# GRU input projections in 256-column pieces: r and z of a block as one piece, n for 128 steps at a time, a slot every second step

### What does this kernel compute?

```python
def cell(h, x):
    gi = x @ W_ih + b_ih
    gh = h @ W_hh + b_hh
    i_r, i_z, i_n = jnp.split(gi, 3, axis=-1)
    h_r, h_z, h_n = jnp.split(gh, 3, axis=-1)
    r = jax.nn.sigmoid(i_r + h_r)
    z = jax.nn.sigmoid(i_z + h_z)
    n = jnp.tanh(i_n + r * h_n)
    h_new = (1.0 - z) * n + z * h
    return (h_new, h_new)
...
x = x + _L0_cond_ref(x, cond_2048, L0_cond_Wq, L0_cond_Wo)
x = x + _L1_cond_ref(cond_2048, x, L1_cond_W_ih, L1_cond_W_hh, L1_cond_b_ih, L1_cond_b_hh)
```

### What does the change do?

An r and z share becomes one of 256 columns for a whole block (before: 128 and 2x64, or 4x64), an n share covers 128 steps (256 columns) instead of 64. One group `f` of a share is issued every second step: r and z in steps 0, 2, 4, 6 of a block, n in steps 9, 11, 13, 15, so that a block's r and z are done in the first half of the block ahead. No share beyond the first ones is computed ahead of the loop. In the loop there are then 60 r and z groups of 256 columns and 16 n groups of 256 columns; before there were 188 r and z groups of 128 or 64 columns and 48 n groups of 128.

```diff
-WHOLE, HALVES = [(0, RZ_PART)], [(0, RZ_PART // 2), (RZ_PART // 2, RZ_PART // 2)]
-
-
-def rz_shares(block, parts):
-    return [("rz", block, RZ_PART * p + at, width) for p, cuts in enumerate(parts) for at, width in cuts]
-
-
-FIRST_SHARES = rz_shares(0, (WHOLE, WHOLE)) + [("n", 0, m, CB) for m in range(KF)]
+N_STEPS = 128
+N_CHUNKS = D // N_STEPS
+RZ_ALL = PARTS * RZ_PART
+FIRST_SHARES = [("rz", 0, 0, RZ_ALL)] + [("n", 0, m, B * N_STEPS) for m in range(KF)]
 SHARES = list(FIRST_SHARES)
-for n in range(1, BLOCKS):
-    chunk, m = (n - 1) // KF + 1, (n - 1) % KF
-    SHARES += rz_shares(n, (WHOLE, HALVES)) + [("n", chunk, m, CB)] if chunk < CHUNKS else rz_shares(n, (HALVES, HALVES))
-AHEAD = len(FIRST_SHARES) + 1
-FILL_AT = dict(enumerate((i, f) for i in range(AHEAD, len(SHARES)) for f in range(KF)))
+FILL_AT = {}
+for block in range(BLOCKS - 1):
+    SHARES.append(("rz", block + 1, 0, RZ_ALL))
+    FILL_AT |= {BLOCK * block + 2 * f: (len(SHARES) - 1, f) for f in range(KF)}
+    chunk, m = block // KF + 1, block % KF
+    if chunk < N_CHUNKS:
+        SHARES.append(("n", chunk, m, B * N_STEPS))
+        FILL_AT |= {BLOCK * block + 2 * KF + 1 + 2 * f: (len(SHARES) - 1, f) for f in range(KF)}
 
 EVACUATE_AT = {t + 1: i for t, (i, f) in FILL_AT.items() if f == KF - 1}
 
-BIAS_AT = {t + 1: SHARES[i][1] for t, i in EVACUATE_AT.items()
-           if SHARES[i][0] == "rz" and SHARES[i][2] + SHARES[i][3] == PARTS * RZ_PART}
+BIAS_AT = {t + 1: SHARES[i][1] for t, i in EVACUATE_AT.items() if SHARES[i][0] == "rz"}
...
-               act.activation(n_pairs[at // PC][:, chunk_steps(n), :, at % PC, 1],
-                               gi_sum[i % 2][:, 0:width].rearrange("p (s b) -> p s b", s=CH), ACT.Identity,
+                act.activation(n_pairs[at // PC][:, N_STEPS * n:N_STEPS * (n + 1), :, at % PC, 1],
+                               gi_sum[i % 2][:, 0:width].rearrange("p (s b) -> p s b", b=B), ACT.Identity,
                                bias=bias_n[:, at:at + 1]).then_inc(gi_made, 1)
...
-        for i in range(len(FIRST_SHARES), AHEAD):
-            evacuate(i)
...
-            if t % CH == 0:
-                dve.wait_ge(gi_made, shares_until("n", t // CH))
+            if t % N_STEPS == 0:
+                dve.wait_ge(gi_made, shares_until("n", t // N_STEPS))
...
-                               xT[:, f, chunk_steps(n), :].rearrange("p s b -> p (s b)"), start=first, stop=last)
+                               xT[:, f, N_STEPS * n:N_STEPS * (n + 1), :].rearrange("p s b -> p (s b)"),
+                               start=first, stop=last)
...
-        for i in range(AHEAD):
+        for i in range(len(FIRST_SHARES)):
             for f in range(KF):
                 input_share(i, f)
```

### Where does the old version spend its time?

The page is one execution under the profiler, slowest core; times in us unless marked ns, Lnnn a source line. Parts: engine busy times, 40 slices in busy tenths (PEclk is TensorE's granted clock), DMA queues, the critical chain, the costliest instruction groups (busy, mean ns, idle before and its releaser), DMA issues.

```text
span 949.0 us, 42709 instructions; the slowest of 8 cores (945.1 to 949.0 us)
## 1 busy us (share of the span) xinstructions
PE 885.0 (93%) x18598; PEld 490.0 (52%) x18598; DVE 494.9 (52%) x2669; ACT 447.8 (47%) x1944; POOL 193.9 (20%) x611
## 2 busy tenths in 40 slices
PE   6598979999999999999999999999999999999997
PEld 2132355555555555555555555555555555555443
DVE  3658355555555555555555555555555555555554
ACT  1245534454444445454444545454544445444443
POOL 2478721111111111111111111111111111111111
PEclk7799989999999999999999999999999999999999
DMA  7785200000000000000000000000000000000000
GB/s 125 120 181 157 101 7 3 8 4 9 3 9 3 9 4 19 4 9 3 7 4 4 8 3 19 4 8 4 9 3 9 3 4 20 3 9 4 9 2 13
DMA packets 15919, 22.01 MB, mean 23 GB/s; under 512 B 1866, under 2 KB 12786, under 8 KB 15732
## 3 DMA queue, kind: packets, MB, share of 16 engines
q1 hardware_dynamic: 15732, 19.29, 9.1%
HBM read 9.78 MB, written 1.05 MB: 11 GB/s over the span
## 4 chain that ended last, share of the span: by engine, by line
PE 60%; DVE 15%; ACT 8%; issue 2%; POOL 0%; DMA 0%; SPq 0%; DVEq 0%; ACTq 0%
PE sums L904 57%; DVE turned_r L843 5%; ACT z_triples L816 4%; DVE states L856 4%; ACT h_triples L819 4%; DVE n_pairs L843 4%; PE gi_sum L885 2%; DVE turned_z L843 2%; POOL rz_rows L755 0%; PE y_turned L897 0%; DMA even_seeds<-rz_rows 0%; PE gi_sum L880 0%; SPq L726 0%; ACT y_rows L799 0%; ACT sums L794 0%
## 5 line engine op out<-in xcount | busy, mean ns | idle before, releaser
L904 PE MATMUL sums<-whh,states 128*2 128x192 f32 x16384 | 728.8, 327 | 36.5 <-DVE states L856 28.8
L904 PEld LDWEIGHTS sums<-whh,states 128*2 128x2 f32 x16384 | 382.0, 85 | 328.7 <-DVE states L856 141.1
L814 ACT ACTIVATE r_pairs<-turned_r 128x4 f32<-128x4 f32 x512 | 90.5, 177 | 372.0 <-DVE turned_r L843 372.0
L843 DVE STREAM_TRANSPOSE turned_r<-sums 128x64 f32<-128x64 f32 x512 | 130.9, 256 | 252.1 <-PE sums L904 252.1
L762 POOL COPY h_triples<-states 128x4 f32<-128x4 f32 x512 | 98.0, 191 | 692.2 <-DVE states L856 692.2
L856 DVE TENSOR_TENSOR_SCAN states<-z_triples,h_triples 128x12 f32<-128x12 f32 x512 | 93.3, 182 | 141.8 <-ACT h_triples L819 141.8
L843 DVE STREAM_TRANSPOSE n_pairs<-sums 128x64 f32<-128x64 f32 x512 | 134.1, 262 | 0.0
L816 ACT ACTIVATE z_triples<-turned_z 128x4 f32<-128x4 f32 x512 | 106.8, 209 | 36.2
L819 ACT ACTIVATE h_triples<-n_pre 128x8 f32<-128x8 f32 x512 | 108.0, 211 | 0.0
L843 DVE STREAM_TRANSPOSE turned_z<-sums 128x64 f32<-128x64 f32 x512 | 106.2, 207 | 0.0
L852 DVE TENSOR_TENSOR_SCAN n_pre<-r_pairs,n_pairs 128x8 f32<-128x8 f32 x512 | 89.5, 175 | 0.0
(11 more groups left out here) (80 smaller groups left out, 264.4 us busy)
## 6 DMA issues: line engine op xcount, KB each, us to landing
wih<-in_wih SPq DMA_DIRECT2D x4, 768.0 KB
whh<-in_whh SPq DMA_DIRECT2D x4, 768.0 KB
keys<-q_hi SPq DMA_DIRECT2D x12, 128.0 KB, 3.6
qrys<-q_hi SPq DMA_DIRECT2D x12, 128.0 KB, 3.7
x_proj<-in_x SPq DMA_DIRECT2D x4, 256.0 KB, 3.6
keys<-q_mid SPq DMA_DIRECT2D x8, 128.0 KB, 4.5
qrys<-q_mid SPq DMA_DIRECT2D x8, 128.0 KB, 4.8
x_res<-in_x SPq DMA_DIRECT2D x2, 512.0 KB, 7.1
```

What stands on the lines that cost most here:

```text
L814: act.activation(r_pairs[p][:, :, :, 1], turned_r[p][:, 0:B, :], ACT.Sigmoid).then_inc(pairs_made[p], 1)
L843: return dve.transpose(out, sums[t % 2][:, p, gate * PC * DK:gate * PC * DK + PC * DK])
L904: mm = pe.matmul(sums[t % 2][DK * j:DK * j + B, p, 0:SUMS], states[:, t, k // PC, :, k % PC, 2], whh[:, k, j, p, :], start=False, stop=(k ...
```

### How long did it take before?

| What | Value |
|---|---|
| Time, median of 3 runs | 948.95 us (948.3 to 949.99) |
| Profiled execution, span of its slowest core | 949.0 us |
| Spans of the 8 cores | 945.1 to 949.0 us |
| Mean granted TensorE clock of the cores | 0.980 to 0.987 |
| TensorE matmuls busy | 885.0 us (93%) |
| of these the recurrence, `sums<-whh,states` | 728.8 us, 16384 instructions |
| r and z pieces in and ahead of the loop, `gi_sum<-wih,xT` | 63.5 us, 1600 instructions |
| n pieces, `gi_sum<-xT,wih` | 27.3 us, 128 instructions |
| VectorE, ScalarE, GpSimd busy | 494.9, 447.8, 193.9 us |

### What was predicted before the run?

The prediction took 256 serial GRU steps of 3.13 us, each a loop of state, matmuls, VectorE and ScalarE, as the bound. It summed 948.95 + 2.7 (n pieces) - 0.3 (y) to about 951.4 us, range 946.5 to 956.5.

### What happened to the run time?

About level: a run takes 0.35% more time than it did.

The changed kernel takes 952.11 us (median of 16 runs), the kernel before 949.25 us in 16 runs beside it: a ratio of 1.0035, 95% interval 1.0022 to 1.0048, so slower by 0.2 to 0.5%. This ratio and those of the experiments leave out slow runs, which took over 1.5% more than the fastest of the same kernel: one of 16 before, two of six and four of seven in the last two experiments. TensorE's busy time fell from 885.0 to 869.5 us, and the time still rose.

A forecast was written before the change was run, and what follows sets the result against it.

The forecast's parts named there:

- fewer pieces free nothing: In the loop, steps without a piece still stall 0.29 us for VectorE and last as long, so nothing is gained.
- 256 r and z columns just fit: In the loop's wait: piece about 0.62 us, needing 0.43 of the 0.47 us available; sixty times, cost about 0.
- the n pieces do not fit: In the loop, whole-array n pieces of 256 columns delay it by 0.17 us each, sixteen times: +2.7 us.
- the transpositions of y return about 0.3 us: In the loop, y transpositions no longer sharing a step with a piece return perhaps 0.3 us.
- the wider first n pieces hide ahead of the loop: Ahead of the loop, first n pieces grow by about 3.5 us, hidden in TensorE's 4.67 us idle time.
- the way to a faster kernel: Shorter idle ahead of the loop keeps TensorE's clock up; first step's matmuls 2.85, not 5.30 us; 946.3 us; faster: chance 0.23.

The follow-up runs named there:

- the last two experiments: Changed kernel with n pieces as four 128x32 matmuls: ratio 1.0008 to the kernel before; the same plus y transpositions in steps without a piece: 0.9991.

### Why was the prediction right on the sum and wrong in two terms?

The prediction was 951.4 us, slower by 0.26%; measured were 952.11 us and 0.35% (0.22 to 0.48%). A piece is one group of the input projections' matmuls, put behind the matmuls of a step; r and z pieces run on four 128x32 positions of the array, n pieces on the whole of it.

- **That fewer pieces free nothing: right.** A step of the recurrence is 3.13 us (the two starts that the prediction took are 3.14 apart) because each waits for the state of the one before. Steps without a piece, or with 64, 128 or 256 r and z columns, have medians of 3.13 to 3.14 us. TensorE became 15 us less busy, and its waiting for VectorE's state grew from 28.8 to 49.6 us.
- **That 256 r and z columns just fit: right.** The estimate of 0.62 us for the piece is what the trace shows, and the step stays at 3.13 us. The next step's matmuls, which run in 128x2 pieces on the same four column positions, start 0.47 us behind the piece's start, when the state is there; where they do not wait for the state, in the slow first step, they start 0.43 us behind it, the need that was forecast.
- **That the n pieces do not fit: right, and a bit more than forecast.** This is the main cause of the slowdown: each of 16 n pieces of 256 columns on the whole array costs 0.21 us (its step and the next together take 6.48 instead of 6.27 us), 3.4 us in all; forecast were 0.17 and 2.7. The reason is the shape, not the width: with the same columns as four 128x32 matmuls side by side the step is 3.13 us and the 253 steps from the third to the last take 794.42 instead of 797.73 us. On the whole array the piece starts 0.12 us later in the step (2.78 against 2.66 us), and the next step's matmuls start 0.63 us behind it, close to the piece's whole 0.70 us, where behind a 128x32 piece of 0.62 us they can start after 0.43. The Trainium skill, TensorEngine Tiling (Array Packing), section Tiling Modes, says that changing the tiling mode drains TensorE. The trace agrees: the delays at both ends appear at whole-array pieces and vanish when the piece keeps the recurrence's column positions. How much of them is a drain and how much the loading of weights is not shown: the weights of a 128x32 piece begin to load 2.50 us into the step, under the recurrence's matmuls, those of a whole-array piece only with the piece, at 2.78. With 128 columns the delay still fitted into the wait for the state (such a step averaged 3.15 us and the one behind it 3.12), so the kernel before did not show it as a loss.
- **That the transpositions of y return about 0.3 us: wrong, they cost 1.6 us.** TensorE transposes the output y in four steps of every 64, in one whole-array matmul each. The step that failed was to look only at the y that lost their neighbour. Before, all 12 of those in the loop shared a step with a 64-column r and z piece and were free, so there was nothing to return. After, every second one stands behind a 256-column r and z piece, where the wait is already used up: 0.27 us, six times. With the y transpositions moved to steps without a piece and nothing else changed, the 253 steps took 1.6 us less (796.13 us) and the ratio to the kernel before was 1.0012 (0.9999 to 1.0024).
- **That the wider first n pieces hide ahead of the loop: right, but counted as 0 and worth 0.8 to 2.4 us.** The loop starts 11.7 us after the first input piece as before, when the seeds (the r and z inputs of the first steps) arrive. TensorE's idle time there fell from 4.67 to 2.24 us: 3.3 us more of n pieces, less 0.9 for an r and z share that is no longer computed ahead, which the prediction left out. The first two steps fell from 8.66 us (the most before; core 0 had 7.82) to 7.82 us on five cores and 6.27 on three. This was named as the way to a faster kernel, with the n delay absorbed, at 946.3 us (by its own terms, 2.85 instead of 5.30 us, it is 948.95 - 2.45, or 946.5, and 946.2 with the y term). The first step came down to 2.78 us on three cores only, and the n delay was not absorbed.

The misses nearly cancel (against the forecast +1.9 us for y and +0.7 for n, -0.8 to -2.4 for the first steps), so that the sum came out within 0.7 us is luck. With both costs removed, n on 128x32 positions and y in free steps, the 253 steps take 792.81 us, against 792.93 before the change. The whole kernel was then at 0.9991 of the time before (0.9975 to 1.0007), so that it is faster is not shown.

### What carries over to other kernels?

Work put into a wait is free until it fills the wait, and then costs most of its excess every time (an n step was 0.27 us longer, the step behind it 0.06 shorter); so count the wait in the trace (here 0.47 us from the start of a 128x32 piece to the next state), add up all that is put into one step, and spread the pieces so that no two share it. Here it paid to give filler matmuls the tile shape of the work around them: the same 256 columns were free in the recurrence's column positions and cost 0.21 us on the whole array. Fewer and wider instructions on an engine that waits for a chain do not shorten the chain.

### What did the runs show of the hardware?

- A matmul on the whole array between matmuls on 128x32 or 128x2 positions started 0.12 us later than a piece on 128x32 positions did, and let the next ones start only about at its end (0.63 of 0.70 us), where behind a 128x32 piece they started 0.43 us into its 0.62. Among themselves, 16 pieces of either shape took the same time (7.17 and 7.12 us).
- The weights of a 128x32 piece began to load 0.16 us ahead of its matmuls, under those of the recurrence; the weights of a whole-array piece began with it.
- After 4.4 to 4.7 us without matmuls, the first step ran slowly on all eight cores before the change: 4.47 to 5.30 us for matmuls that take 2.85 us later, at a granted clock of 0.50 (1.2 GHz) on core 7. After 2.0 to 2.3 us it was mixed in the changed kernel: 2.78 us on three cores at 1.00 (2.4 GHz, core 0), 4.25 to 4.46 us on five (0.63 as the mean of the stretch, core 1). The idle times do not tell them apart: 2.01 to 2.18 us on the three, 2.01 to 2.30 on the five.
- The clock can fall when the matmuls have already resumed: on the five cores it was 1.00 at the start of the first step and fell to 0.50 between 0.6 and 1.1 us later, while TensorE was busy.
- From 145 to 940 us of the changed kernel's profiled execution the granted clock was 1.00 on all eight cores, with TensorE busy for 745 to 746 of the 795 us on each.
